# Four row buffers and four output buffers for the routed tiles of a mixture-of-experts stage, gathers issued six tiles ahead of the add

## The chip, the cores and the metric

The kernel runs on one core of a Trainium2 chip. The time is the device time of one execution in microseconds (us). "Before" is the kernel as it was, and the change is measured against it. The core has five engines that matter here: PE (TensorE), ACT (ScalarE), DVE (VectorE), POOL (GpSimd) and SP (SyncE, which only issues transfers). Each runs its own list of instructions in order, and they wait for each other on semaphores.

## The reference, cut to what matters

The first half (a retention-like attention with a gate) is untouched. The second half is a mixture of experts on 4096 tokens of 512 numbers, 8 experts of inner width 352, two per token, and a shared expert of inner width 704:

```python
probs = jax.nn.softmax(x @ gate_w.T, axis=-1)
routing_weights, selected = jax.lax.top_k(probs, 2)
routing_weights = routing_weights / (routing_weights.sum(-1, keepdims=True) + 1e-20)
combine = jnp.sum(one_hot(selected, 8) * routing_weights[..., None], axis=1)
out = jax.nn.silu(x @ shared_gate.T) * (x @ shared_up.T) @ shared_down.T
g = jnp.einsum('nh,eih->nei', x, expert_gate)
u = jnp.einsum('nh,eih->nei', x, expert_up)
y = jnp.einsum('nei,ehi->neh', jax.nn.silu(g) * u, expert_down)
out = out + jnp.einsum('neh,ne->nh', y, combine)
```

The result is x1 + tanh(g_ffn) * out, where the input of the experts is the normalised x1.

## The kernel before, in words

The kernel has three stages: the scores, the mix, and `ffn_stage`, which the change touches. All intermediate rows are in DRAM: `xn_s` holds the normalised rows, 4096 and a blank tile of 128. `ffn_stage` has two parts.

The shared expert comes first (16 batches of 256 tokens, PE lines L1439 and L1451). Beside it DVE works out the routing, in a tile called `route`, and POOL writes a table to DRAM that says for each of NJ = 71 tiles of 128 places which row it takes and with what weight; POOL then loads it as `slots`. A tile belongs to one expert, whose number PE reads from `experts`.

The routed part runs over j = 0 to 70. For each tile:

- POOL, `fetch(j)` (L1406): an indirect DMA gathers 128 rows of 2 KB from `xn_s` into one of two row buffers, `xg` (the first half of the tile `pair`). It waits until PE has turned tile j-2, which used the same buffer.
- PE, `turn_x(j)` (L1466): four transposes into `x_ps`. ACT (L1159) and DVE (L1350) split the result into a high and a low part in `xt`.
- PE, `up_routed(j)` (L1513): 16 matmuls into `mm_ps`; ACT takes the silu (L1149), DVE multiplies (L1340) into `h`.
- PE, `turn_h(j)` (L1487) and `down_routed(j)` (L1528): three transposes and six matmuls.
- ACT, `y_of(j)` (L1166): scales the rows by their routing weight into one of two output buffers, `y_out` (the second half of `pair`). It waits until scatter j-2, which read the same buffer, has landed.
- POOL, `scatter(j)` (L1416): an indirect DMA that adds the 128 rows to the output in DRAM. Tiles of two experts may hold the same token, so it waits until scatter j-1 has landed as well as for `y_ready`.

PE is software-pipelined: in step j it does `up_routed(j + 1)`, `turn_x(j + 2)`, `turn_h(j)`, `down_routed(j - 1)`. POOL's list is written by hand and runs in order:

```python
for i in range(NJ + 4):
    if i < NJ:
        fetch(i, i % 2)
    if i >= 4:
        scatter(i - 4, i % 2)
```

So behind the first gathers every `fetch(j + 1)` stands behind `scatter(j - 4)`. Besides, SP loads the split weights of experts 2 to 7 (L1086 in six pieces and L1089 for the last), each when the expert whose buffer it takes is done.

Of the kernel before, what the change touches and what calls it, by code (L numbers as in the profile page):

```python
# [23 lines left out]
F32, F32R, BF16, I32 = mybir.dt.float32, mybir.dt.float32r, mybir.dt.bfloat16, mybir.dt.int32  # L24
ALU = mybir.AluOpType
ACT = mybir.ActivationFunctionType
AX = mybir.AxisListType

P = 128
B, S, DIM = 16, 256, 512  # L30
# [7 lines left out]
NJ = (2 * B * S + E * (P - 1)) // P  # L38
# [10 lines left out]
def wait(e, sem, count):  # L49

    if isinstance(count, int) and count <= 0:
        return
    e.wait_ge(sem, count)
# [865 lines left out]
def ffn_stage(nc, io, keep):  # L919
    ctx = ExitStack()  # L920
    with ctx:
        def sb(name, shape, dt):
            return ctx.enter_context(nc.sbuf_tensor(name, shape, dt))
# [4 lines left out]
        def sem(name):  # L928
            return ctx.enter_context(nc.semaphore(name))

        def two(name):
            return [sem(name + "0"), sem(name + "1")]

        ident, gates, logits, ring, slots = (keep[n] for n in ("ident", "gates", "logits", "ring", "slots"))
# [6 lines left out]
        pair = sb("pair", [P, 4, DIM], F32)  # L941
# [16 lines left out]
        put_rec = sb("put_rec", [P, 2, 2, 2, 2], I32)  # L958

        stage = pair[:, :, :].rearrange("p a b -> p (a b)")[:, 0:4 * INT].rearrange("p (a b) -> p a b", a=2)  # L960
        xg, y_out, blank_row = pair[:, 0:2, :], pair[:, 2:4, :], pair[:, 3, :]
        rank = route[:, 0:2 * NT * E].rearrange("p (a t e) -> p a t e", a=2, e=E)
        before = route[:, 2 * NT * E:3 * NT * E].rearrange("p (t e) -> p t e", e=E)
        work = route[:, 3 * NT * E:4 * NT * E].rearrange("p (t e) -> p t e", e=E)
# [15 lines left out]
        gu_made, silu_ready, h_ready = sem("gu_made"), sem("silu_ready"), sem("h_ready")  # L980
        a_high, a_low, down_made, acc_ready = sem("a_high2"), sem("a_low"), sem("down_made"), sem("acc_ready")
        ht_made, ht_high, ht_low = sem("ht_made"), sem("ht_high"), sem("ht_low")
        xg_loaded, xe_made, xe_high, xe_low = two("xg_loaded"), sem("xe_made"), sem("xe_high"), sem("xe_low")
        y_ready, scattered, ex_loaded = sem("y_ready"), two("scattered"), sem("ex_loaded")
        block = ctx.enter_context(nc.Block())

        RS = SR + 1
# [41 lines left out]
        def y_routed(k):  # L1029
            return mm_ps[:, 4 + k, :]  # L1030
# [63 lines left out]
        def _(act):  # L1094
# [61 lines left out]
            def xe_high_of(j, k):  # L1156
                act.wait_ge(xe_made, j + 1)
                act.wait_ge(gu_made, NS - RS * (1 - k) if j < 2 else NS + j - 1)
                act.activation(xt[:, k, 0, 0, :], x_ps[:, :], ACT.Copy, scale=1.0 / SPLIT).then_inc(xe_high, 1)  # L1159

            def y_of(j, k):
                act.wait_ge(down_made, NS + j + 1)
                if j == 1:
                    act.wait_ge(pad_store, 32)
                wait(act, scattered[k], 16 * (j // 2))
                act.activation(y_out[:, k, :], y_routed(k), ACT.Identity,  # L1166
                               scale=slots[:, j, 1:2].bitcast(F32)).then_inc(y_ready, 1)

            for k in range(2):
                act.wait_ge(split_store[k], 8 * (NM - KEPT))  # L1170
            xe_high_of(0, 0)
            xe_high_of(1, 1)
            silu_routed(0, 0)
# [192 lines left out]
        @block.gpsimd  # L1366
        def _(pool):
            for s in keep["x1_store"] + keep["xn_store"] + keep["xt_store"]:
                pool.wait_ge(s, 16 * B)
            pool.memset(blank_row, 0.0).then_inc(pool_zero, 1)  # L1370
            pool.wait_ge(pool_zero, 1)
            pool.dma_start(io["xn_pad"], blank_row).then_inc(pad_store, 16)
            pool.dma_start(io["out_pad"], blank_row).then_inc(pad_store, 16)
            pool.dma_start(io["table"], slots[:, :, :]).then_inc(table_clear, 16)
            pool.wait_ge(table_clear, 16)
            pool.wait_ge(slots_ready, 1)

            def put(i, k):

                wait(pool, put_done[k], 64 * ((i - k) // 2) if isinstance(i, int) else (i - k) * 32)  # L1380
                two_tiles = slice(2 * i, 2 * i + 2) if isinstance(i, int) else bass.ds(2 * i, 2)
                pool.tensor_copy(put_at[:, k, :, :], table_at[:, :, two_tiles]).then_inc(staged, 1)
                for r in range(2):
                    pool.tensor_copy(put_rec[:, k, r, :, 0], token[:, two_tiles]).then_inc(staged, 1)
                pool.tensor_copy(put_rec[:, k, :, :, 1].bitcast(F32), weight[:, :, two_tiles]).then_inc(staged, 1)

                wait_alone(pool, staged, 4 * i + 4, passed)
                for r in range(2):
                    for q in range(2):
                        pool.indirect_dma_start(io["table_cells"], bass.IndirectOffsetOnAxis(ap=put_at[:, k, r, q:q + 1], axis=0),  # L1390
                                                put_rec[:, k, r, q, :], None).then_inc(put_done[k], 16)

            pairs(pool, NT // 2, 2, put)
            for k in range(2):
                pool.wait_ge(put_done[k], 64 * (NT // 4))
            pool.dma_start(slots[:, :, :], io["table"]).then_inc(table_loaded, 16)
            pool.wait_ge(table_loaded, 16)
            pool.wait_ge(pad_store, 32)
            pool.wait_ge(chunk_low, NM)
            for s in keep["xn_store"]:  # L1400
                pool.wait_ge(s, 16 * B)

            def fetch(j, k):

                wait(pool, xe_made, j - 1)
                pool.indirect_dma_start(xg[:, k, :], None, io["xn_rows"],  # L1406
                                        bass.IndirectOffsetOnAxis(ap=slots[:, j, 0:1], axis=0)).then_inc(xg_loaded[k], 16)

            def scatter(j, k):

                pool.wait_ge(y_ready, j + 1)
                if j == 0:
                    for q in range(2):
                        pool.wait_ge(acc_store[q], 16 * B)
                wait_alone(pool, scattered[1 - k], 16 * ((j + 1) // 2), passed)
                pool.indirect_dma_start(io["out_rows"], bass.IndirectOffsetOnAxis(ap=slots[:, j, 0:1], axis=0),  # L1416
                                        y_out[:, k, :], None, compute_op=ALU.add).then_inc(scattered[k], 16)

            for i in range(NJ + 4):
                if i < NJ:  # L1420
                    fetch(i, i % 2)
                if i >= 4:
                    scatter(i - 4, i % 2)
            for k in range(2):
                pool.wait_ge(scattered[k], 16 * len(range(k, NJ, 2)))

        @block.tensor
        def _(pe):
# [31 lines left out]
                pe.matmul(x_ps[:, NT * E:2 * NT * E], ones[:, :], chosen, start=True, stop=True).then_inc(rank_made, 1)  # L1460

            def turn_x(j, k):
                pe.wait_ge(xg_loaded[k], 16 * (j // 2 + 1))
                wait(pe, xe_low, j)
                for c in range(KC):
                    mm = pe.transpose(x_ps[:, c * P:(c + 1) * P], xg[:, k, c * P:(c + 1) * P], ident[:, :])  # L1466
                mm.then_inc(xe_made, 1)

            for s in keep["shared_loaded"]:
# [238 lines left out]
```

## Time and profile before

| | us |
|---|---|
| median of 3 runs | 1221.14 (1220.6 to 1233.97) |
| profiled execution, its own time | 1212.82 |
| its span, first to last instruction | 1210.9 |
| PE busy | 1071.7 (89%) |
| POOL busy | 577.0 (48%) |
| mean granted clock of PE | 0.945 of full |

All durations below come from the profiled execution. Its own time is 1.9 us more than its span and 8.3 us less than the median of the other runs. The routed part fills about the last 450 us of the span. "Landing" is the time from the issue of a transfer to its completion; a DMA named as a releaser is one on whose completion an engine waited. A busy PE isn't PE at its peak, since matmuls overlap.

### The profile page before, as it was taken

The page shows a single profiled execution, that of the slowest core. Times are in us where ns is not written, and L with a number is a line of the kernel's source. Part 1 is how long each engine was busy: PE and PEld are TensorE (multiplying, and loading weights), DVE is VectorE, ACT ScalarE, POOL GpSimd, SP SyncE. Part 2 cuts the span into 40 slices and gives each one's busy share as a digit, 9 for nine tenths or more (in the row PEclk, how much of TensorE's full clock was granted, in tenths as well). Part 3 has the DMA queues.
Part 4 walks back from the last instruction along what each step waited for, and adds up shares of the span by engine and source line. Part 5 has one row for each costly group of instructions (what it writes and reads, how often), then busy time and mean ns, then how long its engine had stood idle before and what let it go on. Part 6 is the DMA issues. An engine that isn't in the chain of part 4 may idle for free.

```text
span 1210.9 us, 21224 instructions
## 1 busy us (share of the span) xinstructions
PE 1071.7 (89%) x6586; PEld 959.3 (79%) x6586; DVE 601.5 (50%) x1170; ACT 496.6 (41%) x953; POOL 577.0 (48%) x531
## 2 busy tenths in 40 slices
PE   5999997899889998699999998888879788898993
PEld 4899986788779987689998998777768677777882
DVE  6766655677777776475555554222222222222321
ACT  3444354445555554334444443333323333333331
POOL 7898842746765552047760001233334433444442
PEclk8999999889998888899999999989899999999996
DMA  9998956686666554446798995777585858544553
GB/s 349 333 302 297 308 190 231 261 299 213 222 209 236 202 202 176 164 155 204 254 313 299 326 336 181 196 188 200 114 204 114 210 110 200 101 88 88 96 96 44
DMA packets 102508, 251.58 MB, mean 208 GB/s; under 512 B 13184, under 2 KB 21888, under 8 KB 101664
## 3 DMA queue, kind: packets, MB, share of 16 engines
q1 hardware_dynamic: 65760, 160.93, 39.3%
q0 software_dynamic: 24704, 63.93, 22.8%
q10 hardware_dynamic: 11968, 25.69, 5.7%
q8 instruction: 49, 0.80, 0.3%
q14 instruction: 27, 0.22, 0.0%
HBM read 146.30 MB, written 104.21 MB: 207 GB/s over the span
## 4 chain that ended last, share of the span: by engine, by line
PE 32%; DMA 26%; DVE 10%; issue 8%; ACT 4%; POOL 2%; SPq 0%; DVEq 0%; POOLq 0%; ACTq 0%
DMA out_dram<-pair,slots 15%; PE mm_ps L1439 11%; DMA pair<-xn_s,slots 8%; PE mm_ps L1451 5%; PE y_ps L903 5%; PE mm_ps L1528 3%; POOL out_dram L1416 2%; PE u_ps L861 2%; DVE xt_split L787 2%; PE o_ps L876 1%; PE x_ps L1466 1%; PE mm_ps L1513 1%; DVE x_xn L745 1%; DMA c_in<-ctx_dram 1%; DVE o_stats L727 1%
## 5 line engine op out<-in xcount | busy, mean ns | idle before, releaser
L1416 POOL DMA_INDIRECT out_dram<-pair,slots x71 | 113.0, 1591 | 243.6 <-DMA out_dram<-pair,slots 151.8
L1513 PE MATMUL mm_ps<-ring,xt 128*128 x1136 | 200.2, 330 | 3.5 <-issue 2.2
L1513 PEld LDWEIGHTS mm_ps<-ring,xt 128*128 128x128 f32 x1136 | 190.9, 193 | 13.8 <-issue 7.9
L1439 PEld LDWEIGHTS mm_ps<-xt,ring 128*128 128x128 f32 x1408 | 179.7, 191 | 18.5 <-issue 9.1
L1439 PE MATMUL mm_ps<-xt,ring 128*128 128x256 f32 x1408 | 182.3, 282 | 9.4 <-DMA xt<-xt_s 8.0
L1340 DVE SCALAR_TENSOR_TENSOR h<-silu,mm_ps 128x352 f32<-128x352 f32 x71 | 37.0, 521 | 248.8 <-ACT silu L1149 248.8
L1406 POOL DMA_INDIRECT pair<-xn_s,slots x71 | 70.6, 995 | 137.8 <-issue 108.5
L1528 PE MATMUL mm_ps<-ring,ht_split 128*128 (+1 forms) x426 | 127.4, 438 | 3.9 <-issue 3.2
L1528 PEld LDWEIGHTS mm_ps<-ring,ht_split 128*128 128x128 f32 (+1 forms) x426 | 82.7, 204 | 30.2 <-issue 16.9
L903 PE MATMUL y_ps<-ring 128*128 128x512 f32 x384 | 96.1, 408 | 9.0 <-DVE ring L780 9.0
L1451 PE MATMUL mm_ps<-ring,a_split 128*128 128x512 f32 x352 | 97.7, 396 | 3.2 <-DVE a_split L1305 3.2
L451 PE MATMUL w_ps<-ring 128*128 128x512 f32 x384 | 97.3, 403 | 2.4 <-ACT w_out L260 2.2
L836 POOL TENSOR_TENSOR w_out<-w_out,affine 128x512 f32<-128x512 f32 x32 | 41.2, 1286 | 114.4 <-ACT w_out L669 114.4
L903 PEld LDWEIGHTS y_ps<-ring 128*128 128x128 f32 x384 | 74.2, 197 | 27.0 <-DVE ring L780 11.6
L1466 PE MATMUL x_ps<-ident,pair 128*128 128x128 f32 x284 | 47.4, 291 | 52.7 <-DMA pair<-xn_s,slots 51.4
L1149 ACT ACTIVATE silu<-mm_ps 128x352 f32<-128x352 f32 x71 | 32.9, 464 | 145.3 <-PE mm_ps L1513 145.3
L1466 PEld LDWEIGHTS x_ps<-ident,pair 128*128 128x128 f32 x284 | 31.9, 144 | 68.5 <-DMA pair<-xn_s,slots 65.7
L451 PEld LDWEIGHTS w_ps<-ring 128*128 128x128 f32 x384 | 71.0, 192 | 17.4 <-ACT w_out L260 2.7
L1166 ACT ACTIVATE pair<-mm_ps,slots 128x512 f32<-128x512 f32 x71 | 48.8, 688 | 87.5 <-PE mm_ps L1528 80.0
L1350 DVE SCALAR_TENSOR_TENSOR xt<-xt,x_ps 128x512 fp32r<-128x512 f32 x71 | 48.8, 687 | 69.6 <-ACT xt L1159 68.6
L1390 POOL DMA_INDIRECT table_s<-put_rec,put_at x64 | 66.5, 1039 | 27.4 <-issue 13.7
L1159 ACT ACTIVATE xt<-x_ps 128x512 fp32r<-128x512 f32 x71 | 42.4, 598 | 64.7 <-PE x_ps L1466 64.2
(178 smaller groups left out, 1881.4 us busy)
## 6 DMA issues: line engine op xcount, KB each, us to landing
ring<-expert_s SPq DMA_DIRECT2D x36, 640.0 KB, 5.0
x_in<-x_dram SPq DMA_DIRECT2D x32, 512.0 KB, 5.9
xt_s<-xt_split SPq DMA_DIRECT2D x32, 512.0 KB, 2.6
xt<-xt_s SPq DMA_DIRECT2D x32, 512.0 KB, 5.9
ring<-shared_s SPq DMA_DIRECT2D x4, 2112.0 KB, 9.8
pair<-gu_dram SPq DMA_DIRECT2D x24, 352.0 KB, 4.6
ct_in<-ctx_t_dram SPq DMA_DIRECT2D x16, 512.0 KB, 6.3
c_in<-ctx_dram SPq DMA_DIRECT2D x16, 512.0 KB, 6.6
```

The source lines that it names most:

```text
L451: mm = pe.matmul(w_ps[:, :], a[:, k, q, c, :], w[:, c, :], start=(c == 0 and n == 0), stop=(c == KC - 1 and n == 2))
L903: mm = pe.matmul(y_ps[:, q, :], a[:, q, c, :], w[:, c, :], start=(c == 0 and n == 0), stop=(c == KC - 1 and n == 2))
L1166: act.activation(y_out[:, k, :], y_routed(k), ACT.Identity, scale=slots[:, j, 1:2].bitcast(F32)).then_inc(y_ready, 1)
L1350: dve.scalar_tensor_tensor(out=xt[:, k, 0, 1, :], in0=xt[:, k, 0, 0, :].bitcast(F32), scalar=1.0 - SPLIT, in1=x_ps[:, :], op0=ALU.mult, op ...
L1390: pool.indirect_dma_start(io["table_cells"], bass.IndirectOffsetOnAxis(ap=put_at[:, k, r, q:q + 1], axis=0), put_rec[:, k, r, q, :], None) ...
L1406: pool.indirect_dma_start(xg[:, k, :], None, io["xn_rows"], bass.IndirectOffsetOnAxis(ap=slots[:, j, 0:1], axis=0)).then_inc(xg_loaded[k], 16)
L1416: pool.indirect_dma_start(io["out_rows"], bass.IndirectOffsetOnAxis(ap=slots[:, j, 0:1], axis=0), y_out[:, k, :], None, compute_op=ALU.add ...
L1439: mm = pe.matmul(gu_shared(k, side), ring[:, at:at + P], xt[:, b % 2, :, p, c * P:(c + 1) * P], start=(c == 0 and p == 0), stop=(c == KC - ...
L1451: mm = pe.matmul(y_shared(b, q), a_split[:, n % 4, p, q * P:(q + 1) * P], ring[:, at:at + DIM], start=(r == 0 and p == 0), stop=(r == SR))
L1466: mm = pe.transpose(x_ps[:, c * P:(c + 1) * P], xg[:, k, c * P:(c + 1) * P], ident[:, :])
L1513: mm = pe.matmul(gu_routed(k, side), xt[:, k, 0, p, c * P:(c + 1) * P], ring[:, bass.ds(r * EXW + at, INT)], start=(c == 0 and p == 0), st ...
L1528: mm = pe.matmul(y_routed(k), ht[0:rows, k, p, c * P:(c + 1) * P], ring[0:rows, bass.ds(r * EXW + part_start(p, KC + c), DIM)], start=(c = ...
```

## The change

There are now four row buffers: tiles j with j % 4 < 2 use `pair` as before, the others a new tile `rows`. There are four output buffers too: the third and fourth lie in `route`, which is free by then (ACT waits once for `experts_ready`, after the last use of it). `fetch(j)` waits for tile j-4 to be turned, and `y_of(j)` for scatter j-4. POOL issues gather i and then scatter i-6, where it was i-4. The scatters still wait each for the one before it. No arithmetic changes.

```diff
--- before.py
+++ after.py
@@ -958,7 +958,15 @@
         put_rec = sb("put_rec", [P, 2, 2, 2, 2], I32)
 
         stage = pair[:, :, :].rearrange("p a b -> p (a b)")[:, 0:4 * INT].rearrange("p (a b) -> p a b", a=2)
-        xg, y_out, blank_row = pair[:, 0:2, :], pair[:, 2:4, :], pair[:, 3, :]
+        rows = sb("rows", [P, 2, DIM], F32)
+        blank_row = pair[:, 3, :]
+
+        def xg(j):
+            return (pair if j % 4 < 2 else rows)[:, j % 2, :]
+
+        def y_out(j):
+            return pair[:, 2 + j % 2, :] if j % 4 < 2 else route[:, j % 2 * DIM:(j % 2 + 1) * DIM]
+
         rank = route[:, 0:2 * NT * E].rearrange("p (a t e) -> p a t e", a=2, e=E)
         before = route[:, 2 * NT * E:3 * NT * E].rearrange("p (t e) -> p t e", e=E)
         work = route[:, 3 * NT * E:4 * NT * E].rearrange("p (t e) -> p t e", e=E)
@@ -980,8 +988,9 @@
         gu_made, silu_ready, h_ready = sem("gu_made"), sem("silu_ready"), sem("h_ready")
         a_high, a_low, down_made, acc_ready = sem("a_high2"), sem("a_low"), sem("down_made"), sem("acc_ready")
         ht_made, ht_high, ht_low = sem("ht_made"), sem("ht_high"), sem("ht_low")
-        xg_loaded, xe_made, xe_high, xe_low = two("xg_loaded"), sem("xe_made"), sem("xe_high"), sem("xe_low")
+        xg_loaded, xe_made, xe_high, xe_low = [sem(f"xg_loaded{k}") for k in range(4)], sem("xe_made"), sem("xe_high"), sem("xe_low")
         y_ready, scattered, ex_loaded = sem("y_ready"), two("scattered"), sem("ex_loaded")
+        AHEAD = 6
         block = ctx.enter_context(nc.Block())
 
         RS = SR + 1
@@ -1162,12 +1171,14 @@
                 act.wait_ge(down_made, NS + j + 1)
                 if j == 1:
                     act.wait_ge(pad_store, 32)
-                wait(act, scattered[k], 16 * (j // 2))
-                act.activation(y_out[:, k, :], y_routed(k), ACT.Identity,
+                if j >= 4:
+                    act.wait_ge(scattered[k], 16 * (j // 2 - 1))
+                act.activation(y_out(j), y_routed(k), ACT.Identity,
                                scale=slots[:, j, 1:2].bitcast(F32)).then_inc(y_ready, 1)
 
             for k in range(2):
                 act.wait_ge(split_store[k], 8 * (NM - KEPT))
+            act.wait_ge(experts_ready, 1)
             xe_high_of(0, 0)
             xe_high_of(1, 1)
             silu_routed(0, 0)
@@ -1402,9 +1413,9 @@
 
             def fetch(j, k):
 
-                wait(pool, xe_made, j - 1)
-                pool.indirect_dma_start(xg[:, k, :], None, io["xn_rows"],
-                                        bass.IndirectOffsetOnAxis(ap=slots[:, j, 0:1], axis=0)).then_inc(xg_loaded[k], 16)
+                wait(pool, xe_made, j - 3)
+                pool.indirect_dma_start(xg(j), None, io["xn_rows"],
+                                        bass.IndirectOffsetOnAxis(ap=slots[:, j, 0:1], axis=0)).then_inc(xg_loaded[j % 4], 16)
 
             def scatter(j, k):
 
@@ -1414,13 +1425,13 @@
                         pool.wait_ge(acc_store[q], 16 * B)
                 wait_alone(pool, scattered[1 - k], 16 * ((j + 1) // 2), passed)
                 pool.indirect_dma_start(io["out_rows"], bass.IndirectOffsetOnAxis(ap=slots[:, j, 0:1], axis=0),
-                                        y_out[:, k, :], None, compute_op=ALU.add).then_inc(scattered[k], 16)
-
-            for i in range(NJ + 4):
+                                        y_out(j), None, compute_op=ALU.add).then_inc(scattered[k], 16)
+
+            for i in range(NJ + AHEAD):
                 if i < NJ:
                     fetch(i, i % 2)
-                if i >= 4:
-                    scatter(i - 4, i % 2)
+                if i >= AHEAD:
+                    scatter(i - AHEAD, i % 2)
             for k in range(2):
                 pool.wait_ge(scattered[k], 16 * len(range(k, NJ, 2)))
 
@@ -1460,10 +1471,10 @@
                 pe.matmul(x_ps[:, NT * E:2 * NT * E], ones[:, :], chosen, start=True, stop=True).then_inc(rank_made, 1)
 
             def turn_x(j, k):
-                pe.wait_ge(xg_loaded[k], 16 * (j // 2 + 1))
+                pe.wait_ge(xg_loaded[j % 4], 16 * (j // 4 + 1))
                 wait(pe, xe_low, j)
                 for c in range(KC):
-                    mm = pe.transpose(x_ps[:, c * P:(c + 1) * P], xg[:, k, c * P:(c + 1) * P], ident[:, :])
+                    mm = pe.transpose(x_ps[:, c * P:(c + 1) * P], xg(j)[:, c * P:(c + 1) * P], ident[:, :])
                 mm.then_inc(xe_made, 1)
 
             for s in keep["shared_loaded"]:
```

On POOL, the ramp of the routed part. Before, two gathers go out unhindered, three more wait for the turned tile, and then the first scatter:

```order
249 L1406 DMA pair<-xn_s,slots 128x512 [waits xn_store0,chunk_low,xn_store1,pad_store,table_loaded]
250 L1406 DMA pair<-xn_s,slots 128x512
251 L1406 DMA pair<-xn_s,slots 128x512 [waits xe_made] x3
252 L1416 DMA out_dram<-pair,slots 4224x512 [waits acc_store1,y_ready,acc_store0]
253 L1406 DMA pair<-xn_s,slots 128x512 [waits xe_made]
254 L1416 DMA out_dram<-pair,slots 4224x512 [waits y_ready,scattered0]
```

The same place of the changed kernel:

```order
249 L1417 DMA pair<-xn_s,slots 128x512 [waits xn_store0,chunk_low,xn_store1,pad_store,table_loaded]
250 L1417 DMA pair<-xn_s,slots 128x512
251 L1417 DMA rows<-xn_s,slots 128x512 x2
252 L1417 DMA pair<-xn_s,slots 128x512 [waits xe_made] x2
253 L1417 DMA rows<-xn_s,slots 128x512 [waits xe_made]
254 L1427 DMA out_dram<-pair,slots 4224x512 [waits acc_store1,y_ready,acc_store0]
255 L1417 DMA rows<-xn_s,slots 128x512 [waits xe_made]
256 L1427 DMA out_dram<-pair,slots 4224x512 [waits y_ready,scattered0]
```

Four gathers now go out at once, seven stand ahead of the first scatter instead of five, and from there on gather and scatter alternate as they did, with the gather's tile two further on.

On ACT, the scaling of the third to the fifth output tile. Before:

```order
525 L1159 ACTIVATE xt<-x_ps 128x512 [waits gu_made,xe_made]
526 L1154 ACTIVATE ht_split<-h_ps 128x384 [waits down_made,ht_made]
527 L1166 ACTIVATE pair<-mm_ps,slots 128x512 [waits scattered0,down_made]
531 L1166 ACTIVATE pair<-mm_ps,slots 128x512 [waits scattered1,down_made]
535 L1166 ACTIVATE pair<-mm_ps,slots 128x512 [waits scattered0,down_made]
```

And changed:

```order
525 L1168 ACTIVATE xt<-x_ps 128x512 [waits gu_made,xe_made]
526 L1163 ACTIVATE ht_split<-h_ps 128x384 [waits down_made,ht_made]
527 L1176 ACTIVATE route<-mm_ps,slots 128x512 [waits down_made]
531 L1176 ACTIVATE route<-mm_ps,slots 128x512 [waits down_made]
535 L1176 ACTIVATE pair<-mm_ps,slots 128x512 [waits scattered0,down_made]
```

The order on ACT is the same. The third and fourth tile go to `route` and wait for no scatter, and the fifth is the first that does.

## Rows read from the trace of the kernel before

**Rows 1.** Page, parts 1, 4 and 5: span, chain that ended last, POOL's two groups.

```profile
span 1210.9 us, 21224 instructions
...
DMA out_dram<-pair,slots 15%; PE mm_ps L1439 11%; DMA pair<-xn_s,slots 8%; PE mm_ps L1451 5%; PE y_ps L903 5%; PE mm_ps L1528 3%; POOL out_dram L1416 2%; PE u_ps L861 2%; DVE xt_split L787 2%; PE o_ps L876 1%; PE x_ps L1466 1%; PE mm_ps L1513 1%; DVE x_xn L745 1%; DMA c_in<-ctx_dram 1%; DVE o_stats L727 1%
...
L1416 POOL DMA_INDIRECT out_dram<-pair,slots x71 | 113.0, 1591 | 243.6 <-DMA out_dram<-pair,slots 151.8
...
L1406 POOL DMA_INDIRECT pair<-xn_s,slots x71 | 70.6, 995 | 137.8 <-issue 108.5
```

**Rows 2.** Chain in order of time, 1113 to 1180: start us, us, what.

```profile
1146.23 4.75 DMA out_dram<-pair,slots
1150.98 0.03 POOLq L60
1151.01 0.79 issue
```

**Rows 3.** Timeline of POOL, 740 to 1211: start, us, instruction, idle before and releaser.

```profile
768.56 1.64 POOL L1416 DMA_INDIRECT out_dram<-pair,slots  x1 [7.56 <-ACT pair L1166]
...
822.40 1.59 POOL L1416 DMA_INDIRECT out_dram<-pair,slots  x1 [3.24 <-DMA out_dram<-pair,slots]
824.30 0.99 POOL L1406 DMA_INDIRECT pair<-xn_s,slots  x1 [0.30 <-issue]
828.01 1.59 POOL L1416 DMA_INDIRECT out_dram<-pair,slots  x1 [2.72 <-DMA out_dram<-pair,slots]
...
836.20 1.59 POOL L1416 DMA_INDIRECT out_dram<-pair,slots  x1 [5.30 <-ACT pair L1166]
...
1201.94 1.55 POOL L1416 DMA_INDIRECT out_dram<-pair,slots  x1 [3.60 <-DMA out_dram<-pair,slots]
```

**Rows 4.** Waits of POOL, 760 to 1211: us in total, times, longest.

```profile
POOL out_dram L1416 <- DMA out_dram<-pair,slots: 151.8, 51, 5.2
POOL out_dram L1416 <- ACT pair L1166: 79.8, 17, 7.6
...
POOL out_dram L1416 <- issue: 12.0, 3, 4.1
```

**Rows 5.** Timeline of all engines, 827.5 to 838: PE's turning and down matmuls, ACT's scaling.

```profile
830.60 0.94 PE L1466 MATMUL x_ps<-ident,pair 128*128 128x128 f32 x4 [2.68 <-DMA pair<-xn_s,slots]
...
831.87 2.74 PE L1528 MATMUL mm_ps<-ring,ht_split 128*128 x6
...
834.64 0.69 ACT L1166 ACTIVATE pair<-mm_ps,slots 128x512 f32<-128x512 f32 x1 [1.94 <-PE mm_ps L1528]
```

**Rows 6.** Timeline of all engines, 745 to 830: two turnings with no wait ahead.

```profile
764.25 0.63 PE L1466 MATMUL x_ps<-ident,pair 128*128 128x128 f32 x4
...
769.37 0.60 PE L1466 MATMUL x_ps<-ident,pair 128*128 128x128 f32 x4
```

**Rows 7.** L1416 (scatters), then L1406 (gathers), issued in 760 to 1035: landing.

```profile
DMA to landing us min/median/max: 4.5/4.8/6.6
...
DMA to landing us min/median/max: 3.4/5.3/7.3
```

**Rows 8.** L1416, then L1406, issued in 1120 to 1180: landing.

```profile
DMA to landing us min/median/max: 4.6/4.7/6.0
...
DMA to landing us min/median/max: 3.9/4.1/4.7
```

**Rows 9.** Transfers issued by SP: the first and last of the experts' weights.

```profile
753.42 20.36 SPq L1086 DMA_DIRECT2D ring<-expert_s  x6
...
1027.05 0.32 SPq L1089 DMA_DIRECT2D ring<-expert_s  x1
```

**Rows 10.** Windows: us, PE busy, PEld, DVE, ACT, POOL, PEclk, DMA share, GB/s.

```profile
768.00:821.00 53.00, 44.69 (x236) 39.39 (x235) 13.39 (x24) 17.27 (x32) 20.74 (x16) 0.90 0.77 193
821.00:879.00 58.00, 49.11 (x254) 42.17 (x253) 15.06 (x27) 18.57 (x35) 23.31 (x18) 0.91 0.64 153
...
1100.00:1180.00 80.00, 72.84 (x408) 62.36 (x408) 23.41 (x42) 29.86 (x57) 36.65 (x29) 1.00 0.50 93
```

**Rows 11.** Timeline of PE, 821 to 870: a tile after a long wait.

```profile
857.17 0.66 PE L1466 MATMUL x_ps<-ident,pair 128*128 128x128 f32 x4 [2.79 <-DMA pair<-xn_s,slots]
...
865.67 0.60 PE L1466 MATMUL x_ps<-ident,pair 128*128 128x128 f32 x4
```

## The prediction

> **What bounds the kernel now.** I read the chain of work that ended last first. Over the span its largest piece is the landing of the scatters, 15%, and the gathers' landing is third, 8%; both can only stand in the routed part, while no PE line of that part is above 3% [rows 1]. PE is the busiest engine of the page, but the end is not set by it there. The groups say the same: POOL sat idle 243.6 us ahead of its 71 scatters, 151.8 of them for the scatter before [rows 1].
>
> The chain in order of time shows the loop in its pure form: a scatter lands 4.75 us after its issue, then 0.03 + 0.79 us pass, and the next one starts [rows 2]. That is 5.57 us a tile. The scatters add to the same output rows, so one waits for the other, and neither kernel changes that. Call this the scatter chain.
>
> POOL's timeline gives what it comes to: from the first scatter (768.56) to the last (1201.94) are 433.38 us for 70 intervals, 6.19 us each [rows 3], which is more than 5.57. Two of the intervals show why. From 822.40 to 828.01 the scatter before was the releaser: 5.61 us. From 828.01 to 836.20 it was ACT's scaling: 8.19 us [rows 3]. So some scatters leave late because their data isn't there. The waits count them: 51 scatters wait for the DMA, 151.8 us in all, 2.98 each; 17 wait for ACT, 79.8 us, and 3 for nothing that the trace shows, 12.0 us [rows 4].
>
> Why was the data late? PE waited 2.68 us for a gather before it could turn the tile at 830.60; only behind this in its list came the down matmuls (831.87), and then the scaling (834.64) for the scatter at 836.20 [rows 5]. That gather was issued at 824.30, right behind the scatter of 822.40, as POOL's list has it [rows 3]. This closes a second loop: scatter j-4, gather j+1, turning j+1, down matmuls j-2, scaling j-2, scatter j-2. It took 836.20 - 822.40 = 13.8 us for two scatters, 6.9 each: 1.90 until the gather is issued, 6.30 until PE turns, 4.04 until the scaling starts, 1.56 until the scatter. It is longer than two steps of the scatter chain (11.1) wherever gathers are slow: in the stretch in which expert weights are loaded (753 to 1031 or so [rows 9]) they land in 5.3 us in the median and up to 7.3 [rows 7], afterwards in 4.1 [rows 8].
>
> **The change, part by part.** Gathers issued six ahead and four row buffers: the gather behind scatter j-4 is now that of tile j+3. The second loop spans four scatters, and its 13.8 us give 3.45 a tile, less than 5.57. A gather that takes 7.3 us is covered too. What is late next is the scatter chain itself. No instruction is added: 71 gathers and 71 scatters remain, and a scatter is still followed by one gather (0.30 + 1.00 us) that lies inside the wait for the landing, which leaves 2.7 us idle even after it [rows 3].
>
> Four output buffers: `y_of(j)` waits for scatter j-4. With two buffers and a gap-free chain ACT would have to wait for nearly every scatter, with `ht_high`, `silu` and PE's next tile queued behind it in its list; with four, scaling may run up to four tiles in front. In the packed chain, PE turns tile j+3 at 1.90 + 6.30 after scatter j-4, and y of tile j is ready 4.04 + 0.69 later, 12.9 us after scatter j-4, while scatter j leaves at 4 x 5.8 = 23. The slack is about 10 us, so a stalled tile no longer shows.
>
> PE as next bound: with no wait between, it turns a tile every 769.37 - 764.25 = 5.12 us [rows 6], less than 5.57. So it keeps ahead of the chain at full clock. If a tile is at half clock all through, it costs more: from 857.17 to 865.67 are 8.5 us, part of it at half clock [rows 11]. In 768 to 879 the granted clock is 0.90 [rows 10], a fifth of the time at the lower level (1.2 of 2.4 GHz); 5.12 + 0.2 x 3.4 = 5.8 us a tile is then about the chain's pace beside the loads. I cost the clock at nothing: the slack covers it, and without that cover at 0 to 0.2 us for 30 tiles, 6 us.
>
> The ramp: two more gathers at once, during the shared expert, and nothing waits for them. The first scatter needs y of tile 0, and the seven gathers ahead of it are bound to tiles turned by then: the gather of tile 6 needs tile 2, and tile 3 is turned at 764.25 [rows 6], before the first scatter. I leave it at 768.56; 0 us. ACT's wait for `experts_ready` is for an event several hundred us old: 0. The tail behind the last scatter stays.
>
> The sum: 19 intervals of the 70 are not ended by the DMA: 16 by ACT (the first scatter opens the count and takes 7.56 of the 79.8) and 3 by "issue", together 72.2 + 12.0 = 84.2 us idle. As DMA-ended ones they would have 19 x 2.98 = 56.6. The difference is **27.6 us** [rows 3, 4]. The bounds: landings that end a wait are a choice of the longer ones. If the 19 landed in the median 4.8 [rows 7], an interval would be 5.62 and idle time 2.73; gain 84.2 - 51.9 = 32. Against this, the waits without a visible cause may be POOL's own and stay (3 x 1.1 = 3 us less), and more scatters now fall beside the loads. I take 27. 1212.8 - 27 = 1185.8 for the profiled execution; on the scale of the median, 1221.1 - 27 = **1194**. That is 2.2%, just over the 2% (24.4 us) that a measurement of this kernel can tell from no change. Own range of this case: 1187 to 1201.
>
> **The rivals.** (a) Landings grow. All of the late scatters went out when the gather ahead had landed; now each has one close in front, beside the weights. Gathers show what this can cost: 5.3 against 4.1 us [rows 7, 8]. Scatters show next to nothing so far, 4.8 against 4.7, and the 51 DMA-ended ones already have a gather as close, which speaks against. If the 34 scatters beside the loads take the 5.3 of the gathers, 34 x 0.5 = 17 us are given back: 1211.
>
> The Trainium skill ("DMA: Bandwidth & Descriptors", section "Issuing engines are not separate DMA queues") says that transfers of all issuing engines run on the same 16 engines and interleave. By that rule packing gathers and scatters closer beside the weights would lengthen each, and it speaks for this rival; rows 7 agree for gathers only.
>
> (b) The change doesn't reach the cause: if a gather isn't late because of where it stands but PE stalls on something else in the same stretch, late scatters stay, and some 5 us are gained: 1216. The 2.68 us in front of the turning speak against.
>
> (c) Slower: TensorE's clock. PE still waits for a gather in every tile, some 0.5 us each, since it is faster than the chain. If this holds the clock at the lower level for more of the time, PE becomes the bound. It decides where 5.12 + 3.4 f exceeds 6.19, which is f = 0.31, a granted clock below 0.84; at f = 0.45 a tile takes 6.65, 70 tiles 466 us, 32 more than now: 1253. Against it: from 1100 to 1180 PE waited in such small pieces at a clock of 1.00 [rows 10], and it was the long waits ahead of 830.60 and 857.17 that came with slow matmuls.
>
> The Trainium skill ("TensorE: Matmul & The Clock Gate", section "HAM oscillation — how this bites in real kernels") describes a kernel whose waits for DMA throw the array back to half rate tile after tile. By that rule the waits that remain might cost as in (c), and the long ones that go would give clock back; the rows of 1100 to 1180 are on the second side.
>
> **How the numbers follow.** Forecast 0.62; (a) 0.22; (b) 0.08; (c) 0.05; 0.03 for a larger gain, if the scatters also land faster. Most of the forecast's own range lies beyond 24.4 us of gain, and I give it 0.50 of the 0.62; with the larger gain that is 0.53 for faster by over 2%. Same: 0.12 + 0.22 + 0.08 = 0.42. Slower 0.05. The range reaches from landings in the median or a little below (gain 36) to (a) with a margin: 1185 to 1213.
>
> **What the profile of the changed kernel would show.** First scatter near 768.5 and the 70 intervals in about 406 us, 5.8 each; nearly all of POOL's waits ahead of scatters on the scatter before, and next to none on ACT; scatter landings as now, 4.8 in the median; gathers that land as late as now but PE's waits for them short and out of the chain; the chain a row of scatters from 768 to the end. It is wrong if landings rise by 0.4 us in the mean (27.6/70), or if ACT's scaling still releases scatters, or if the granted clock of the routed part falls.

## The result and the profile after

| | before | changed |
|---|---|---|
| median of 4 runs | 1220.87 us (1218.77 to 1233.97) | 1185.35 us (1182.18 to 1189.95) |
| span of the profiled execution | 1210.9 | 1182.4 |

The ratio is 0.9697, 95% interval 0.9631 to 0.9764: 3.0% faster. In later rounds, on two chips, the changed kernel gave 0.9752 (0.9723 to 0.9781, 6 runs beside 17), 0.9713, 0.9766 and 0.9782 (2 runs each). The medians of these rounds lie 30.5, 34.6, 34.0 and 32.1 us apart, so 2.5% or a little more, somewhat over 30 us, is the better figure.

The spans of the two profiled executions differ by 28.5 us. Of POOL's timeline, the first and the last scatter, and three in the quiet end (start, duration, instruction, idle before and releaser):

```profile
766.09 1.65 POOL L1427 DMA_INDIRECT out_dram<-pair,slots  x1 [7.60 <-ACT pair L1176]
...
1105.91 1.59 POOL L1427 DMA_INDIRECT out_dram<-route,slots  x1 [2.86 <-issue]
1107.81 1.00 POOL L1417 DMA_INDIRECT pair<-xn_s,slots  x1 [0.30 <-issue]
1111.42 1.59 POOL L1427 DMA_INDIRECT out_dram<-route,slots  x1 [2.62 <-issue]
1113.32 0.99 POOL L1417 DMA_INDIRECT rows<-xn_s,slots  x1 [0.30 <-issue]
1117.07 1.59 POOL L1427 DMA_INDIRECT out_dram<-pair,slots  x1 [2.76 <-issue]
...
1173.15 1.55 POOL L1427 DMA_INDIRECT out_dram<-route,slots  x1 [3.94 <-DMA out_dram<-pair,slots]
```

The 70 intervals sum to 1173.15 - 766.09 = 407.06 us, 5.82 each, where they came to 433.38 in [rows 3].

A trap for the reader of this profile: the waits now name "issue" as the releaser, and the chain of the page breaks off after one scatter. Here are POOL's waits, which answer to [rows 4]:

```profile
POOL out_dram L1427 <- issue: 191.3, 64, 4.5
...
POOL out_dram L1427 <- ACT pair L1176: 11.5, 2, 7.6
POOL out_dram L1427 <- DMA out_dram<-pair,slots: 10.4, 3, 3.9
```

It isn't true that those 64 waited for nothing. 191.3/64 is 2.99 us, the 2.98 of [rows 4]. The landing tells who released them: the scatter of 1105.91 lands 4.7 us after its issue, and the next starts 0.81 later; the one of 1111.42 lands after 4.8, the next starts 0.85 later. The landing of every scatter, subtracted from the interval that it opens, tells the rest. Landings are read to 0.1 us here, so a sum of 70 can be a few tenths off. 67 of the 70 leave 0.82 us in the mean (0.03 + 0.79 in [rows 2]), and only three leave more, 2.3 us beyond 0.82 in all. In the kernel before 55 left 0.82 and 15 left more, 31.2 us in all. So the late scatters are gone, and the scatter chain has no gaps.

The landings themselves, of scatters and then of gathers issued in 770 to 1035, for [rows 7]:

```profile
DMA to landing us min/median/max: 4.5/4.9/6.6
...
DMA to landing us min/median/max: 4.0/5.8/7.3
```

Gathers beside the weights land even later than before in this profile (5.8 us for 5.3), and it costs next to nothing, as the count above shows. (In the further profiles of the changed kernel below their median is 5.2 to 5.7, in those of the kernel before 5.1 to 5.3.) PE's turning still waits for them, but less (92 times, 117.2 us before; 55 times, 52.9 us now):

```profile
its engine sat idle before it (us, times) until:
  DMA pair<-xn_s,slots: 31.1, 31
  DMA rows<-xn_s,slots: 21.8, 24
```

And the windows, for [rows 10]:

```profile
768.00:821.00 53.00, 51.74 (x295) 45.28 (x296) 17.75 (x33) 21.72 (x42) 22.13 (x18) 1.00 0.86 210
821.00:879.00 58.00, 51.92 (x295) 45.11 (x294) 16.95 (x31) 21.29 (x41) 25.45 (x20) 1.00 0.82 191
...
1060.00:1140.00 80.00, 73.00 (x404) 62.85 (x401) 23.21 (x42) 29.48 (x56) 35.34 (x29) 0.98 0.52 93
```

The granted clock went from 0.90 and 0.91 to 1.00 in the two stretches beside the weights, with PE busy 51.7 us of 53 instead of 44.7. Over the whole span it hardly moved, 0.945 before and 0.943 now, since the routed part is only a little over a third of it.

### The profile page after: what moved, and what is told of

Its sections match the earlier page's. It is cut to its first block and busy times, and to the rows that moved or that the text cites. A ratio compares the mean times of both kernels' runs of the same rounds, so it can differ in the third digit from the quotient of the medians.

```text
span 1182.4 us, 21222 instructions
## 1 busy us (share of the span) xinstructions
PE 1061.8 (90%) x6586; PEld 954.7 (81%) x6586; DVE 601.9 (51%) x1170; ACT 496.4 (42%) x953; POOL 574.3 (49%) x531
## 5 line engine op out<-in xcount | busy, mean ns | idle before, releaser
L1524 PE MATMUL mm_ps<-ring,xt 128*128 x1136 | 197.0, 326 | 3.6 <-issue 2.2
L1524 PEld LDWEIGHTS mm_ps<-ring,xt 128*128 128x128 f32 x1136 | 188.1, 190 | 11.9 <-issue 6.3
L1539 PE MATMUL mm_ps<-ring,ht_split 128*128 (+1 forms) x426 | 119.6, 417 | 9.6 <-issue 7.7
L1427 POOL DMA_INDIRECT out_dram<-pair,slots x36 | 57.3, 1591 | 115.5 <-issue 104.2
L1539 PEld LDWEIGHTS mm_ps<-ring,ht_split 128*128 128x128 f32 (+1 forms) x426 | 77.2, 191 | 36.3 <-issue 24.4
L1427 POOL DMA_INDIRECT out_dram<-route,slots x35 | 55.6, 1589 | 104.6 <-issue 87.1
L1417 POOL DMA_INDIRECT pair<-xn_s,slots x36 | 35.8, 994 | 113.5 <-issue 96.9
L1462 PEld LDWEIGHTS mm_ps<-ring,a_split 128*128 128x128 f32 x352 | 59.6, 189 | 10.5 <-DVE a_split L1316 3.7
L1361 DVE SCALAR_TENSOR_TENSOR xt<-xt,x_ps 128x512 fp32r<-128x512 f32 x71 | 48.8, 687 | 37.4 <-ACT xt L1168 35.6
L861 PE MATMUL u_ps<-ring 128*128 128x256 f32 x384 | 58.0, 315 | 5.1 <-issue 3.6
L861 PEld LDWEIGHTS u_ps<-ring 128*128 128x128 f32 x384 | 55.4, 223 | 5.9 <-issue 5.9
```

What stands on the lines that cost most here:

```text
L861: mm = pe.matmul(u_ps[:, i, (h % 2) * S:(h % 2 + 1) * S], c[:, k, kt, h * HD:(h + 1) * HD], a[:, h, kt, :], start=(n == 0), stop=(n == 5))
L1361: dve.scalar_tensor_tensor(out=xt[:, k, 0, 1, :], in0=xt[:, k, 0, 0, :].bitcast(F32), scalar=1.0 - SPLIT, in1=x_ps[:, :], op0=ALU.mult, op ...
L1462: mm = pe.matmul(y_shared(b, q), a_split[:, n % 4, p, q * P:(q + 1) * P], ring[:, at:at + DIM], start=(r == 0 and p == 0), stop=(r == SR))
L1524: mm = pe.matmul(gu_routed(k, side), xt[:, k, 0, p, c * P:(c + 1) * P], ring[:, bass.ds(r * EXW + at, INT)], start=(c == 0 and p == 0), st ...
L1539: mm = pe.matmul(y_routed(k), ht[0:rows, k, p, c * P:(c + 1) * P], ring[0:rows, bass.ds(r * EXW + part_start(p, KC + c), DIM)], start=(c = ...
```

## The experiments

The spread of the kernel before is wide, 1206 to 1234 us from run to run, so the ratios are read with their intervals, and each profile is split as above: the sum of the 70 intervals, the sum of the landings that open them, and what late scatters add beyond 0.82 us each.

| profile | intervals | landings | late: number, us |
|---|---|---|---|
| before, as predicted from | 433.4 | 344.7 | 15, 31.2 |
| before_again | 440.0 | 356.7 | 15, 25.9 |
| before_third | 436.9 | 347.4 | 18, 31.6 |
| before_p4 | 435.0 | 345.3 | 19, 32.0 |
| before_p5 | 424.5 | 344.0 | 17, 23.1 |
| changed | 407.1 | 347.0 | 3, 2.3 |
| after_again | 403.2 | 343.2 | 3, 2.4 |
| after_third | 406.0 | 346.1 | 3, 2.5 |
| after_p4 | 402.8 | 343.1 | 3, 2.5 |
| after_p5 | 403.6 | 343.7 | 3, 2.4 |
| outs_only | 436.6 | 349.6 | 21, 29.7 |
| order_four | 449.0 | 356.1 | 19, 35.6 |
| rows_only | 411.8 | 351.6 | 3, 2.4 |
| order_five | 408.1 | 348.7 | 2, 1.8 |
| no_weights_before | 410.7 | 338.5 | 11, 14.5 |
| no_weights_after | 397.0 | 336.8 | 3, 2.4 |

### Which part of the change does it

**Four output buffers alone** (outs_only): two row buffers, gathers four ahead.

```diff
-            return (pair if j % 4 < 2 else rows)[:, j % 2, :]
+            return pair[:, j % 2, :]
...
-        AHEAD = 6
+        AHEAD = 4
...
-                wait(pool, xe_made, j - 3)
+                wait(pool, xe_made, j - 1)
```

> Four output buffers alone; two row buffers, gathers four ahead. Theory of the second loop: the late scatters wait for a gather, which this doesn't move; time of the kernel before, within 4 us. Rival, output buffers matter: at least a third of the gain, 1209 or less.

Measured: 1223.68 us, ratio 1.0012 (0.9981 to 1.0043). No gain; late scatters as before.

**All buffers, but the old order** (order_four):

```diff
-        AHEAD = 6
+        AHEAD = 4
```

> All buffers of the change, but the gathers four ahead in POOL's list as before. Theory of the second loop: its length is set by the place in POOL's list (gather j+1 behind scatter j-4), so there is no gain, 1217 to 1222. Rival, the buffers: the gather no longer waits for a turned tile, and most of the gain is there, 1195 or less.

Measured: 1223.65 us, ratio 1.0031 (1.0005 to 1.0058), no gain and at most a trace of a loss. All eight buffers without the new order give nothing, and the late scatters are all there. PE's turning waits for the gathers as before, 137.2 us in 89 waits:

```profile
  DMA rows<-xn_s,slots: 70.0, 45
  DMA pair<-xn_s,slots: 67.2, 44
```

So the gather isn't late for want of a buffer. It is late for its place in POOL's list, behind scatter j-4.

**Gathers five ahead** (order_five):

```diff
-        AHEAD = 6
+        AHEAD = 5
...
-                    scatter(i - AHEAD, i % 2)
+                    scatter(i - AHEAD, (i - AHEAD) % 2)
```

> All buffers of the change, gathers five ahead. The second loop then spans three scatters, 13.8/3 = 4.6 us a tile, below the scatter chain's 5.57, so nearly all of the gain is there: within 5 us of the changed kernel. Rival, the gain grows step by step with the lead: halfway, 1203.

Measured: 1187.15 us, ratio 0.9782 (0.9732 to 0.9832), two late scatters. One step of lead closes it; there is no halfway. This is what a loop says that must only be shorter than the chain: 6.9, then 4.6, then 3.45 us a tile against 5.6.

**Two output buffers** (rows_only): the rest of the change.

```diff
-            return pair[:, 2 + j % 2, :] if j % 4 < 2 else route[:, j % 2 * DIM:(j % 2 + 1) * DIM]
+            return pair[:, 2 + j % 2, :]
...
-                if j >= 4:
-                    act.wait_ge(scattered[k], 16 * (j // 2 - 1))
+                wait(act, scattered[k], 16 * (j // 2))
```

> The change with four row buffers and gathers six ahead, but two output buffers as before (ACT scales tile j after scatter j-2 has landed). Theory of the second loop: the gathers' lead is what counts; ACT's wait leaves 4 to 5 us of slack, so the time is within 4 us of the changed kernel, 1185 to 1190. Rival, output buffers matter: ACT is held at every tile with the silu behind it, PE waits, and half of the gain or more is lost, 1200 or over.

Measured: 1188.52 us, ratio 0.9735 (0.9696 to 0.9774), three late scatters. ACT did wait for a scatter ahead of 67 of its 71 scalings:

```profile
ACT pair L1175 <- DMA out_dram<-pair,slots: 263.9, 67, 5.8
```

That wait doesn't reach the scatters, so the two further output buffers bring nothing that can be measured here.

No run has the lead without the further row buffers. That the lead needs them is argued from the list, not shown.

### Do the weights make the gathers late

SP's large pieces are cut to 16 numbers a row, in both kernels:

```diff
-                    sp.dma_start(ring[:, at + i * width:at + (i + 1) * width].bitcast(F32),
-                                 io["expert_piece"](x, i * width, width)).then_inc(ex_loaded, 16)
+                    sp.dma_start(ring[:, at + i * width:at + i * width + 16].bitcast(F32),
+                                 io["expert_piece"](x, i * width, 16)).then_inc(ex_loaded, 16)
```

> The kernel before, but SP loads only 16 numbers a row of each of the six large pieces of an expert's weights, so experts 2 to 7 compute with what lies in the buffers (left out: their weights). Theory: slow gathers beside the weights make the second loop longer than two steps of the scatter chain; without them gathers land in 4.1 us and nearly all scatters leave on time, 70 intervals of 5.6 us or 392 us, 40 us less than before: 1180. Rival, the wait for the gather has nothing to do with the weights: no more than 10 us less.

Measured: 1187.9 us, ratio 0.9777 (0.973 to 0.9825), 27 us less and not 40. Gathers in 740 to 1035 land in 4.2 us in the median, yet 11 scatters are still late, 14.5 us. Where they are late tells more than the sum. In the first 41 intervals, the stretch in which the kernel before loads weights, its five profiles have 20.1 to 28.4 us of lateness, and this run has 6.0. In the 29 intervals behind them, where no kernel loads weights, they have 3.0 to 7.6, and this run 8.4. So the weights make most of the lateness in their own stretch, and the rest has another cause. Through what they make it isn't separated: gathers land sooner here, but the granted clock from 768 to 879 is 1.00 too, where it was 0.91.

> The same with the changed kernel (left out: the weights of experts 2 to 7, all but 16 numbers a row of each piece). Theory: its intervals already are those of the scatter chain, and only the landings beside the weights shorten: 5.82 to 5.6 us, 10 to 17 us less than the changed kernel, 1170 to 1175, close to the kernel before without weights. Rival, gathers still hold it back: more than 25 us less.

Measured: 1177.96 us, ratio to before 0.9703 (0.9657 to 0.9749). Against the changed kernel (1184.78 on the same chip in another round) that is 7 us less, where 10 to 17 were forecast, and nearly all of it is from landings (336.8 us for 343 to 347). The changed kernel hardly notices the weights, as the first theory had it.

### What bounds the kernel now

**Scatters that write** (plain_write):

```diff
-                                        y_out(j), None, compute_op=ALU.add).then_inc(scattered[k], 16)
+                                        y_out(j), None).then_inc(scattered[k], 16)
```

> The changed kernel with scatters that write the rows instead of adding them (left out: the sum of the experts and the shared part). Theory: the scatter chain is the bound, so every us of landing counts 70 times; a write saves reading the output rows, lands about 0.4 us sooner, and the time falls by 25 to 30 us, until PE at 5.12 us a tile would take over at 48 us. Rival, PE or POOL is as near a bound as the chain: less than 10 us.

Measured: 1127.57 us, ratio 0.928 (0.9245 to 0.9314), 57 us less than the changed kernel. The scatter takes POOL 0.98 us and lands in 2.7:

```profile
L1427 POOL DMA_INDIRECT out_dram<-pair,slots x36: 968/984/992, 769.0 to 1115.6; - x36
...
  ACT pair L1176: 78.6, 27
  ACT route L1176: 73.2, 26
...
DMA to landing us min/median/max: 2.7/2.7/5.6
```

The theory's side is right and its numbers were far off: the add costs 2.1 us of landing, not 0.4, and the gain is 57 us, not 25 to 30, and above the 48 at which PE was to take over. ACT's scaling now releases 53 of the scatters, as the data of PE sets the pace. The timeline of PE has a turning every 5.1 us, with no wait:

```profile
1002.66 0.60 PE L1477 MATMUL x_ps<-ident,rows 128*128 128x128 f32 x4
...
1007.76 0.63 PE L1477 MATMUL x_ps<-ident,rows 128*128 128x128 f32 x4
```

PE waited for no transfer from 768 on. So PE's floor, 5.12 us a tile in the forecast, is there and a little lower: 350.15 us for the 70 intervals, 5.00 each.

**Two scatter chains** (two_chains). Each scatter is split by columns. The output is viewed as rows of 256 numbers, two to a token, and DVE works out their indices (twice the token's, and one more) once. ACT now waits for both halves of the scatter whose buffer it takes.

```diff
+            link(dve.tensor_scalar(half_at[:, 0, :], slots[:, :, 0], 1, None, ALU.logical_shift_left))
+            dve.tensor_scalar(half_at[:, 1, :], half_at[:, 0, :], 1, None, ALU.bitwise_or).then_inc(halves_at, 1)
...
-                wait_alone(pool, scattered[1 - k], 16 * ((j + 1) // 2), passed)
-                pool.indirect_dma_start(io["out_rows"], bass.IndirectOffsetOnAxis(ap=slots[:, j, 0:1], axis=0),
-                                        y_out(j), None, compute_op=ALU.add).then_inc(scattered[k], 16)
+                for c in range(2):
+                    half = slice(c * DIM // 2, (c + 1) * DIM // 2)
...
+                    wait_alone(pool, scattered[c][1 - k], 16 * ((j + 1) // 2), passed)
+                    pool.indirect_dma_start(io["out_halves"], bass.IndirectOffsetOnAxis(ap=half_at[:, c, j:j + 1], axis=0),
+                                            y_out(j)[:, half], None, compute_op=ALU.add).then_inc(scattered[c][k], 16)
```

> The changed kernel with each scatter in two, one for each half of the columns, each half waiting only for the same half of the tile before. If the scatter chain is now the bound, its round trip no longer is one per tile on POOL: a tile costs POOL 2 x 1.6 + 1.0 + 0.9 = 5.1 us, PE 5.12, and a half's landing of 4.4 plus 0.8 is 5.2, so 5.2 to 5.3 a tile, 35 to 40 us less: 1147. Rival, POOL or PE are the bound already or 1 KB rows make the landing no shorter: no gain or a loss.

Measured: 1163.05 us, ratio 0.9592 (0.9546 to 0.9638). It beats both kernels: 22 us less than the changed one, though not the 35 to 40 expected. POOL is the bound in the quiet end. A tile is a gather and two scatters, one after the other with 0.30 us between, 1066.18 - 1061.12 = 5.06 us:

```profile
1061.12 1.58 POOL L1436 DMA_INDIRECT out_dram<-pair,half_at  x1 [0.30 <-issue]
1063.00 1.56 POOL L1436 DMA_INDIRECT out_dram<-pair,half_at  x1 [0.30 <-issue]
1064.86 1.02 POOL L1422 DMA_INDIRECT rows<-xn_s,slots  x1 [0.30 <-issue]
1066.18 1.58 POOL L1436 DMA_INDIRECT out_dram<-pair,half_at  x1 [0.30 <-issue]
```

Over the whole routed part it is 5.47 us a tile (382.75 us for the 71 tiles' scatters), since POOL still waits beside the weights: its idle time ahead of a half scatter is 0.62 us in the mean until 1035 and 0.41 behind it, where the least is 0.30. A half scatter takes POOL as long as a whole one.

### Why the first ratio is larger than the working

> The kernel before, unchanged, run and profiled once more. The profiled execution that the prediction read took 1212.8 us, its other executions 1218.8 and more. Theory A (what the change removes varies from run to run): a run of 1220 us has more late scatters than 16, and its 70 scatter intervals sum to 440 us or so where they came to 433.4. Theory B (the 8 us lie elsewhere): the intervals sum to 433 again, and the first scatter starts at 776 or so where it started at 768.6.

Measured: 1222.81 us (median of 12), its profiled execution 1222.14. The intervals sum to 440.0, as theory A says; but the reason isn't more late scatters (15, 25.9 us). The landings sum to 356.7 for 344.7.

> The changed kernel, unchanged, in more rounds beside the kernel before on one chip, and profiled once more. Open is why the median fell by 35.5 us where the working gave 27 and the two first profiled executions differ by 28.5. Theory A (the profiled execution of before was a short one; a usual one has 12 us more in its scatter landings, as the second profile of before shows, and the change doesn't shorten landings): the ratio in many rounds is 0.975 to 0.98, and profiles of the changed kernel have landings that sum to 347 to 358 us. Theory B (the change also shortens or steadies landings, so that usual runs gain more than the profiled one): the ratio stays at 0.970 and the landings sum to 347 or so again.

Measured: 0.9752 (0.9723 to 0.9781), landings 343.2. The ratio speaks for theory A, the landings for theory B. So more profiles:

> The kernel before, a third profile. Both theories: late scatters cost 25 to 32 us beyond the chain (31.2 and 25.9 so far). Theory A: the landings sum to anything from 344 to 358 us. Theory B: the usual is near 357.

> The changed kernel, a third profile. Late scatters cost 2 to 4 us again. Theory A: the landings sum to anything from 344 to 358 us, as before the change. Theory B: near 347 again.

> The kernel before, a fourth profile. If landings merely vary from run to run: any sum of 343 to 358 us. If the change shortens them: 350 or more, above every one of the changed kernel (343.2 to 347.0 so far).

> The changed kernel, a fourth profile. If landings merely vary: any sum of 343 to 358 us. If the change shortens them: 347 or less.

The fifth of each (before_p5, after_p5) had the same expectations. Four of the five profiles of before have landings of 344.0 to 347.4, inside or beside the 343.1 to 347.0 of the changed kernel; 356.7 is the one exception. Without it the means are 345.4 and 344.6, so that the change shortens landings isn't shown. The chip may be the reason for the exception: outs_only, order_four and rows_only were profiled on the same one, and their landings are long too (349.6, 356.1, 351.6), but the changed kernel has no profile from there. What the change removes varies itself, from 23.1 to 32.0 us of lateness. The intervals of the kernel before spread over 424.5 (little lateness) to 440.0 us (long landings), those of the changed one over 402.8 to 407.1. In the mean of five, 434.0 - 404.5 = 29.4 us: 26.3 are lateness and 3.0 landings, most of these from the one profile. The spans of the same ten executions differ by 31.3 us in the mean. The 2.0 beyond the intervals are a first scatter that starts earlier, at 766.1 to 768.7 for 768.1 to 771.1; the two ranges overlap, and no run shows that this is the change's doing.

## Why the prediction came out as it did

- **The bound and the second loop: right.** Late scatters went with the place of the gather in POOL's list (order_four, order_five), and the chain was left without gaps. The first profile's lateness fell from 31.2 to 2.3 us, 28.9, where the sum had 27.6; the intervals came to 407.1 where the forecast said 406, and the profiled execution to 1184.4 for 1185.8.
- **Where it was wrong: "on the scale of the median, 1221.1 - 27".** The forecast 1194 is 0.978 of before. Measured was 0.9697, whose interval ends at 0.9764; the range began at 1185, and 0.9697 of 1221.1 is 1184.1. The term that was mis-sized is the 27, carried from one execution to the median. The profiled execution was 8.3 us shorter than the median, and I took this offset for something that both kernels keep. The changed kernel's profiled execution was only 1.0 us shorter than its median. Of the 35.5 us between the medians of the result, 28.4 lie between the two profiled executions and 7.1 in the two offsets (8.1 less 1.0, against these medians). The further profiled executions show that such an offset is the luck of the execution: for the kernel before they were 0 to 9.0 us shorter than the median of their own runs, for the changed one between 3.8 us shorter and 4.6 longer. What made one longer was once looked at: in the second profile of before, 9.3 us longer, 6.6 are in the scatter intervals, by 12.0 us more of landings and 5.3 less of lateness. Why the offset of the first profile was so large stays open. The gain is 29.4 us in the intervals and 31.3 in the span in the mean of five profiles, and 30.5 in the rounds with the most runs. That the first ratio says 36 is in part the four runs it rests on, since 0.9752 with 17 runs of before lies inside its interval.
- **The 27 by itself held.** The working had 27.6 from the mean of the DMA-ended waits and 32 from the median landing, less 3 for waits without a visible cause, and took 27 between them. In the first pair lateness fell by 28.9, landings took 2.3 of it back, and the mean of five for lateness is 26.3. Of the 19 intervals that the working counted, 15 were late by this measure. The deduction was about right: three late scatters, 2.3 us, stay. The start of the first scatter, put at 0, came 2.5 us earlier in this pair.
- **Output buffers: right on the wait, and on the slack.** The working says that ACT would have to wait for nearly every scatter with two. It does in rows_only, 67 times, and this isn't seen in the time. So the two further buffers weren't needed.
- **Rival (a), longer landings:** gathers got slower in the first pair, 5.3 to 5.8 us; scatters beside the weights went from 4.8 to 4.9 in the median, and the sum of all landings from 344.7 to 347.0. These 2.3 us are about an eighth of the 17 that the rival charged, and in the mean of five profiles the sum didn't grow at all.
- **Rival (b), the change misses the cause:** refuted, since only three late scatters are left.
- **Rival (c), the clock:** the opposite happened. The granted clock rose from 0.90 and 0.91 to 1.00 from 768 to 879, and the waits of 2.7 us ahead of a turning are gone there; the longest left is 1.8. The Trainium skill ("TensorE: Matmul & The Clock Gate", section "HAM oscillation — how this bites in real kernels") describes waits for DMA that put the array back to half rate. The trace agrees: with the long waits of 768 to 879 the lower clock went too. Now PE isn't the bound, but before the low clock had a share in the second loop. The tile after that of [rows 5] shows it:

```profile
837.24 0.66 PE L1466 MATMUL x_ps<-ident,pair 128*128 128x128 f32 x4
...
838.23 1.66 PE L1528 MATMUL mm_ps<-ring,ht_split 128*128 x6
...
839.92 0.69 ACT L1166 ACTIVATE pair<-mm_ps,slots 128x512 f32<-128x512 f32 x1 [1.01 <-PE mm_ps L1528]
```

  The granted clock of the two stretches, from the windows:

```profile
830.60:834.60 4.00, 4.00 (x14) 3.40 (x15) 1.15 (x2) 1.09 (x2) 0.31 (x1) 0.57 0.93 220
837.20:839.90 2.70, 2.66 (x15) 2.19 (x16) 1.67 (x3) 1.45 (x3) 1.60 (x2) 1.00 0.63 83
```

  From turning to scaling are 2.68 us here and 4.04 in [rows 5], where the down matmuls took 2.74 us instead of 1.66 and the granted clock was 0.57 instead of 1.00. So, as an estimate from these rows, 1.4 of the loop's 13.8 us went with the low clock. The other 12.4 are still more than the chain's 11.1, and no run tells the clock's share of the gain. The working has the 4.04 in its loop and doesn't say this.
- **The weights as the cause of slow gathers:** right for their own stretch, where lateness falls from 20 us or more to 6.0. Behind it scatters are late without them, and over all 70 intervals about half of the lateness stays.

## What to carry to other kernels

When an in-order queue holds both the fetches and the stores of a pipeline, follow the loop that goes fetch, compute, store, next fetch, and divide its time by the number of stores that it spans. It only has to be shorter than the bound: one place of lead did it here, and buffers without the place did nothing. Before a gain is carried from one profiled execution to a median, profile the kernel before several times: here such executions spread over 16 us. And where a serial chain of dependent adds is the bound, splitting it by columns is worth a try (22 us here, on top of the new order; it wasn't run on the kernel before).

## What the runs showed of the hardware

- A scatter of 128 rows of 2 KB that adds lands in 4.8 us in the median and takes POOL 1.59; one that writes lands in 2.7 and takes 0.98. The gather beside adding scatters takes 1.00 and lands in 4.1 to 5.8 in the median.
- A scatter of 128 rows of 1 KB that adds takes POOL 1.57 us, nearly the same, and lands in 3.8 (4.1 beside the weights), with two chains of them side by side: half of the bytes save a fifth of the landing.
- The price of a store that depends on the one before, on this path, is the landing and 0.82 us in the mean; it stayed below 1.0 in 67 of 70 cases.
